# A transformer layer on one core: five engine programs written out call by call, in another order

### What does this kernel compute?

```python
x = x + attn(layernorm(x))          # x: (8, 256, 256)
x = x + ffn(layernorm(x))

# attn: qkv = x @ w_qkv + b_qkv; split by head into q, k, v
q = q * cos + rotate_half(q) * sin  # the same for k; tables by token
logits = einsum('bhqd,bhkd->bhqk', q, k) / 4
logits = where(tril, logits, -9e15)
attn = softmax(logits) @ v          # then @ w_o + b_o

# ffn: one linear layer, weights rounded to -1, 0, 1 times mean |w|
w_t = clip(round(w / (scale + 1e-10)), -1, 1)
ffn = x @ (w + (w_t * scale - w)).T + bias
```

### Which lines change?

Each engine's loop over turns is replaced by a list of calls, one for one, in an order that differs from turn to turn. Among the first batches the projection stands two to four score steps earlier against the scores of its batch than before, later at about the same place; GpSimd's sums of rope stand at other places among its causal selections. Waits that followed from the loop's order become arguments of the calls. All loads of inputs are issued before the first row move, and the moves of high and low parts are separate calls. Row i of part p of `qk_rows` lies at 3 i + p instead of 16 p + i. GpSimd no longer makes any low parts; VectorE makes all. ScalarE normalises, with a shift (minus mean times inverse deviation) that GpSimd makes, and copies the values; the bias of the values goes through `wo` into the output bias once. At the end there are more matmuls of zeros. The diff, cut:

```diff
+        v_bias = sb("v_bias", [P, C])
+        v_bias_cols = sb("v_bias_cols", [P, C, P])
+        shift = sb("shift", [P, T])
+        shift2 = sb("shift2", [P, T])
...
-            def late_loads():
-                sp.wait_ge(spare_made, 1)
-                for i in range(1, SLOTS):
-                    load_rows(i)
-                sp.dma_start(wo[:], w_o.rearrange("(c p) n -> p c n", p=P)).then_inc(w_in, 16)
-                sp.dma_start(wf[:], w_f.rearrange("(c p) n -> p c n", p=P)).then_inc(w_in, 16)
-                for i, b in enumerate((b_o, b_f)):
-                    sp.dma_start(linear_bias[:, i, :], row(b, D)).then_inc(linear_bias_in, 16)
-                for n in range(3, B):
-                    sp.dma_start(xs[:, n], x[n].rearrange("(t p) d -> p t d", p=P)).then_inc(x_in[3], 16)
-            def move_rows(z, r):
+            def move(z, r, part):
+                sp.dma_start(qk_rows[z % SLOTS][ROWS * r + part:ROWS * r + PROD:GROUPS].bitcast(F32),
+                             parts[:, r, MOVED[part], :].bitcast(F32)).then_inc(rows_in[z % SLOTS], 16)
+            def move_high(z, r):
                 wait(sp, high_made, 2 * z + r + 1)
                 wait(sp, scoret_done, FILLS * (z - SLOTS + 1))
-                for part, of in enumerate(MOVED):
-                    if part == 1:
-                        wait(sp, low_made[r], z + 1)
-                    at = ROWS * r + HD * part
-                    sp.dma_start(qk_rows[z % SLOTS][at:at + HD].bitcast(F32),
-                                 parts[:, r, of, :].bitcast(F32)).then_inc(rows_in[z % SLOTS], 16)
+                move(z, r, 0)
+            def move_low(z, r):
+                wait(sp, low_made[r], z + 1)
+                for part in range(1, GROUPS):
+                    move(z, r, part)
...
+            def load_x(n):
+                sp.dma_start(xs[:, n], x[n].rearrange("(t p) d -> p t d", p=P)).then_inc(x_in[min(n, 3)], 16)
+            load_x(0)
+            sp.dma_start(const[:, C_ID:C_COS], consts[:, C_ID:C_COS]).then_inc(consts_in, 16)
+            sp.dma_start(qk_bias[:], qk_b).then_inc(qk_bias_in, 16)
+            sp.dma_start(const[:, C_COS:C_END], consts[:, C_COS:C_END]).then_inc(tables_in, 16)
+            sp.dma_start(spare[:], const_rows.rearrange("r u w s -> (r u) (w s)")).then_inc(spare_in, 16)
+            load_x(1)
+            sp.dma_start(v_bias[:], v_b).then_inc(v_bias_in, 16)
+            load_x(2)
+            sp.dma_start(wo[:], w_o.rearrange("(c p) n -> p c n", p=P)).then_inc(w_in, 16)
+            sp.dma_start(wf[:], w_f.rearrange("(c p) n -> p c n", p=P)).then_inc(w_in, 16)
+            for i, b in enumerate((b_o, b_f)):
+                sp.dma_start(linear_bias[:, i, :], row(b, D)).then_inc(linear_bias_in, 16)
+            for n in range(3, B):
+                load_x(n)
             sp.wait_ge(spare_made, 1)
+            load_rows(1)
+            load_rows(2)
             load_rows(0)
-            for n in range(TURNS):
-                z, a, b, c, d = batches(n)
-                do(b, move_maxima)
-                do(z, move_rows, 0)
-                do(z, move_rows, 1)
-                if n == 0:
-                    late_loads()
-                do(d, store)
+            move_high(0, 0)
+            move_low(0, 0)
+            move_high(0, 1)
+            move_low(0, 1)
+            move_high(1, 0)
+            move_low(1, 0)
+            move_high(1, 1)
+            move_low(1, 1)
...
+            move_high(6, 0)
+            move_low(6, 0)
+            move_high(6, 1)
+            move_low(6, 1)
+            move_maxima(5)
+            store(2)
...
-            def inverse_deviation(dst, mv, var_sem, step_sem, made_sem, b):
+            def inverse_deviation(dst, mv, sh, var_sem, step_sem, made_sem, shift_sem, used_sem, b):
                 wait(pool, var_sem, b + 1)
+                wait(pool, used_sem, b)
                 nc.gpsimd.tensor_scalar(dst[:, 0], mv[:, :, 1], 1.0, EPS, ALU.mult, ALU.add).then_inc(step_sem, 1)
                 wait(pool, step_sem, b + 1)
                 nc.gpsimd.tensor_tensor(dst[:, 1], dst[:, 0], minus_half[:], ALU.pow).then_inc(made_sem, 1)
+                wait(pool, made_sem, b + 1)
+                for t in range(T):
+                    last = nc.gpsimd.tensor_scalar(sh[:, t:t + 1], mv[:, t, 0:1], dst[:, 1, t:t + 1], -1.0, ALU.mult, ALU.mult)
+                last.then_inc(shift_sem, 1)
...
+            add_bias(3)
+            deviation2(2)
+            causal(4, 0)
+            causal(4, 1)
+            causal(4, 2)
+            causal(4, 3)
+            rope_sum(7, pool, 0)
+            rope_sum(7, pool, 1)
+            causal(4, 4)
+            causal(4, 5)
+            add_bias2(3)
+            deviation2(3)
...
+            def normalise(dst, src, sh, rs, made):
+                for t in range(T):
+                    last = nc.scalar.activation(dst[:, t], src[t], ACT.Identity, bias=sh[:, t:t + 1], scale=rs[:, 1, t:t + 1])
+                last.then_inc(made, 1)
+            def first_normalise(y):
+                wait(act, shift_made, y + 1)
+                wait(act, xnt_ps, y)
+                normalise(xn, [xs[:, y, t, :] for t in range(T)], shift, rstd, xn_made)
+            def second_normalise(d):
+                wait(act, shift2_made, d + 1)
+                normalise(xn2, [x2[:, t] for t in range(T)], shift2, rstd2, xn2_made)
+            def v_copy(z):
+                wait(act, v_ps, z + 1)
+                wait(act, pv_done, G * (z - SLOTS + 1))
+                nc.scalar.copy(v[z % SLOTS][:, :, :, 0:HD],
+                               a1_ps[:].rearrange("p (t h d) -> p t h d", t=T, h=H)).then_inc(v_made, 1)
...
+            o_copy(3, 0)
+            exps(4, 0)
+            o_copy(3, 1)
+            exps(4, 1)
+            second_normalise(2)
+            exps(4, 2)
+            v_copy(6)
+            attn_t_copy(3)
+            exps(4, 3)
+            xn2_t_copy(2)
+            high_parts(7, 0)
+            max_t_copy(5)
+            exps(4, 4)
+            high_parts(7, 1)
+            o_copy(4, 0)
+            exps(4, 5)
+            exps(5, 0)
...
+            def value_bias():
+                dve.wait_ge(v_bias_in, 16)
+                nc.vector.tensor_copy(v_bias_cols[:], spread(v_bias[:], 2, P)).then_inc(v_cols_made, 1)
+            def add_value_bias():
+                dve.wait_ge(bias_ps, 1)
+                dve.wait_ge(linear_bias_in, 32)
+                nc.vector.tensor_tensor(linear_bias[:, 0], c_ps[:, 0:D], linear_bias[:, 0], ALU.add).then_inc(bias_made, 1)
...
+            rope_products(5, 0)
+            maxima(4, 0)
+            rope_products(5, 1)
+            maxima(4, 1)
+            low_parts(5, dve, 0)
+            output(0)
+            maxima(4, 2)
+            low_parts(5, dve, 1)
+            residual(1)
+            maxima(4, 3)
+            second_statistics(1)
+            maxima(4, 4)
+            xn_low(6)
+            maxima(4, 5)
+            normalise_attention(2, 0)
+            normalise_attention(2, 1)
+            maxima(5, 0)
+            split_maxima(4)
+            maxima(5, 1)
+            output(1)
...
+            def value_bias():
+                pe.wait_ge(v_cols_made, 1)
+                pe.wait_ge(w_in, 32)
+                for c in range(C):
+                    last = mm(c_ps[:, 0:D], v_bias_cols[:, c, :], wo[:, c, :], start=c == 0, stop=c == C - 1)
+                last.then_inc(bias_ps, 1)
...
-            def xn_transpose(y):
+            def xn_transpose(y, *after):
                 wait(pe, xn_made, y + 1)
                 if y == 0:
                     pe.wait_ge(consts_in, 16)
-                wait(pe, rope_mul, 2 * y)
-                wait(pe, attn_made, T * (y - 3))
+                if after:
+                    wait(pe, *after)
                 transposed(a0_ps, xn, xnt_ps)
...
-            def qk_project(z, s):
+            def qk_project(z, s, *after):
+                if after:
+                    wait(pe, *after)
                 if s == 0:
                     if z == 0:
                         pe.wait_ge(wl_made, C)
                     wait(pe, xnh_made, z + 1)
                     wait(pe, xnl_made, z + 1)
-                    wait(pe, v_made, z)
-                    wait(pe, maxt_made, z - 1)
...
-            def v_project(z):
-                wait(pe, rope_mul, 2 * z + 1)
+            def v_project(z, *after):
+                wait(pe, *after)
...
-            def maxima_transpose(b):
+            def maxima_transpose(b, *after):
+                wait(pe, *after)
                 wait(pe, max_split, b + 1)
-                wait(pe, v_made, min(b + 2, B))
...
-            def o_transpose(c):
+            def o_transpose(c, *after):
+                wait(pe, *after)
                 wait(pe, o_made[0], c + 1)
                 wait(pe, o_made[1], c + 1)
-                wait(pe, rope_mul, 2 * min(c + 4, B))
...
+            qk_project(0, 1, xnl_made, 1)
```

(400 more changed lines are left out.)

308 lines of the change are left out of this document (191 added, 117 removed).

### What did one profiled run look like?

The page is one execution under the profiler, slowest core; times in us unless marked ns, Lnnn a source line. Parts: engine busy times, 40 slices in busy tenths (PEclk is TensorE's granted clock), DMA queues, the critical chain, the costliest instruction groups (busy, mean ns, idle before and its releaser), DMA issues.

```text
span 347.9 us, 4743 instructions
## 1 busy us (share of the span) xinstructions
PE 222.9 (64%) x1833; PEld 166.8 (48%) x1834; DVE 191.6 (55%) x408; ACT 88.2 (25%) x164; POOL 112.9 (32%) x182
## 2 busy tenths in 40 slices
PE   5666440763597495928775686838693679678735
PEld 2554320652476364716654564626572447446523
DVE  3977561299429747483775558475547152714150
ACT  2110100031323232232323132322133223446200
POOL 2314001044304424270526134431327232446420
PEclk9958555595559579885989588967878668989896
DMA  7059996007600850059002920195005900001000
GB/s 251 19 90 120 167 159 103 7 2 113 68 6 3 121 60 8 0 88 125 4 2 43 127 47 3 27 108 76 6 2 91 120 4 2 32 6 33 0 30 30
DMA packets 15639, 20.02 MB, mean 58 GB/s; under 512 B 1384, under 2 KB 10856, under 8 KB 15616
## 3 DMA queue, kind: packets, MB, share of 16 engines
q1 hardware_dynamic: 15328, 18.93, 37.0%
q10 hardware_dynamic: 288, 0.79, 0.6%
HBM read 4.28 MB, written 2.10 MB: 18 GB/s over the span
## 4 chain that ended last, share of the span: by engine, by line
PE 34%; DMA 21%; DVE 18%; SPq 11%; POOL 6%; issue 6%; ACT 3%; POOLq 0%
DMA qk_rows<-parts 19%; PE pv_ps L842 9%; PE c_ps L861 7%; SPq L316 6%; DVE rope_s L578 5%; PE scoret_ps L818 4%; PE a_ps L755 4%; DVE neg_max L595 3%; SPq L305 3%; PE score_ps L793 3%; DVE xn L498 3%; PE a_ps L767 2%; DVE rope_c L575 2%; PE score_ps L787 2%; POOL parts L272 2%
## 5 line engine op out<-in xcount | busy, mean ns | idle before, releaser
L595 DVE TENSOR_REDUCE neg_max<-score_ps 128x2 f32<-128x512 f32 (+1 forms) x96 | 61.7, 683 | 80.6 <-PE score_ps L793 80.5
L358 POOL TENSOR_SCALAR_AFFINE_SELECT probs<-probs 128x256 f32<-128x256 f32 (+1 forms) x96 | 48.1, 513 | 132.9 <-ACT probs L445 131.1
L445 ACT ACTIVATE probs<-scoret_ps 128x512 f32<-128x512 f32 x96 | 52.1, 594 | 91.1 <-PE scoret_ps L818 90.9
L787 PE MATMUL score_ps<-tri_bf,ident_bf 64*128 64x128 bf16 (+1 forms) x96 | 19.0, 285 | 39.3 <-DMA qk_rows<-parts 20.0
L842 PE MATMUL pv_ps<-probs,v 128*32 128x128 f32 (+1 forms) x512 | 34.5, 429 | 0.0
L793 PE MATMUL score_ps<-qk_rows 51*128 51x128 f32 (+1 forms) x256 | 32.7, 363 | 0.0
L818 PE MATMUL scoret_ps<-qk_rows 53*128 53x256 f32 (+1 forms) x256 | 31.1, 347 | 1.5 <-ACT probs L445 0.9
L578 DVE SCALAR_TENSOR_TENSOR rope_s<-a_ps,qk_bias,const 64x256 f32<-64x256 f32 x64 | 31.0, 484 | 0.9
L711 PE MATMUL pv_ps<-const,attn 128*128 128x128 f32 x32 | 7.5, 379 | 35.9 <-DVE attn L613 35.9
L348 POOL TENSOR_SCALAR rstd<-mean_var 128x2 f32<-128x2 f32 x16 | 3.4, 214 | 78.6 <-DVE mean_var L507 78.4
L787 PEld LDWEIGHTS score_ps<-tri_bf,ident_bf 64*128 64x128 bf16 x96 | 6.4, 108 | 45.0 <-issue 19.9
(11 more groups left out here) (85 smaller groups left out, 391.3 us busy)
## 6 DMA issues: line engine op xcount, KB each, us to landing
qk_rows<-parts SPq DMA_DIRECT2D x48, 256.0 KB, 7.7
xs<-in_x SPq DMA_DIRECT2D x8, 256.0 KB, 12.3
out_y<-xs SPq DMA_DIRECT2D x8, 256.0 KB, 5.1
wqkv<-in_w_qkv ACTq DMA_DIRECT2D x2, 384.0 KB, 4.1
qk_rows<-spare_r SPq DMA_DIRECT2D x6, 80.0 KB
const<-in_consts SPq DMA_DIRECT2D x1, 256.0 KB, 4.6
wo<-in_w_o SPq DMA_DIRECT2D x1, 256.0 KB, 10.9
wf<-in_w_f SPq DMA_DIRECT2D x1, 256.0 KB, 16.3
```

The source lines that it names most:

```text
L358: nc.gpsimd.affine_select(out=blk, in_=blk, compare_op=ALU.is_ge, fill=0.0, base=0, pattern=[[0, blk.shape[1]], [1, P]], channel_multiplie ...
L445: nc.scalar.activation(probs[n // 6][:, n % 6, :], scoret_ps[n % 2][:], ACT.Exp, scale=HD ** -0.5).then_inc(exp_done, 1)
L595: nc.vector.tensor_reduce(neg_max[a % 2][:, t, r, pairs.start:pairs.stop], score_ps[r][:].rearrange("p (h k) -> p h k", k=keys), AX.X, ALU ...
L787: mm(diagonal, (ident_bf if i == r else swap_bf)[rows, :], tri_bf[rows, 0:len(pairs), :], start=i == 0, stop=False, skip_group_check=True)
```

### How long did it take before?

| | before |
|---|---|
| time, median of 3 | 348.97 us |
| profiled execution: its time, span | 349.6 us, 347.9 us |
| granted TensorE clock, mean | 0.769 |
| TensorE matmul busy | 222.9 us (64%) |
| VectorE busy | 191.6 us (55%) |
| GpSimd busy | 112.9 us (32%) |
| ScalarE busy | 88.2 us (25%) |
| chain that ended last, by engine | PE 34%, DMA 21%, DVE 18%, SP queue 11%, POOL 6% |
| most of it by line | transfer of `parts` into `qk_rows` 19% |

### Did it help?

Run time went down by 25.7%.

The changed kernel takes 259.68 us (median of 4 runs, 257.38 to 260.52) against 349.25 us before: a ratio of 0.743, interval 0.737 to 0.748. Lines of the page after: span, busy time of the engines, busy tenths and granted clock in 40 slices, and the chain by engine.

A forecast was written before the change was run, and what follows sets the result against it. The prediction took a loop of waits through all engines and the row transfer to bound the kernel's middle, then TensorE's order; 45 us from six turns and 7 us from the start gave 349 - 52 = 297 us, range 276 to 322.

The forecast's parts named there:

- the spacing: Rows of `qk_rows` three partitions apart: the prediction said they may shorten the row transfer a little, with no size given.
- The turn becomes 29.8 us, six turns give 45 us: Middle turns: TensorE's order sets the turn, 29.8 us in place of 37.3, 7.5 us less each, 45 us over six.
- one late stretch of 40 us: The stretch from 290 us before the change: TensorE busy 32.3 of 40 us at clock 0.91, taken for the new turn.
- the two factors of the sum: TensorE's granted clock of 0.91 and busy share of 32.3 of 40 us, used to forecast the new turn.
- The end: The part from batch 7's first scores on; the forecast sum held no term for it.
- 11.2 us pass between the last rope product and GpSimd's sum: In the middle loop, from 212.85 to 224.06 us: GpSimd's sum stands behind selections that wait for exponentials not yet made.
- The loop through the row transfer bounds the turn: Middle turns: waits run through score maxima, rope, sums, low parts and about 10.5 us of row transfer, 37.3 us a turn.
- The start: Before batch 1's scores: loads issued ahead of all row moves take about half of a 15.5 us wait, 7 us less.
- The way to the other side: Normalising and value copies between ScalarE's exponentials add 8 us a turn, about 353 us in all; chance of slower 0.06.

### Why was the prediction wrong: right direction, too much work in a turn, too small a stretch?

**The main cause.** The order of the calls. With normalising, value copy and low parts moved and the rows three apart, but the old loop over turns, the kernel took 314.8 us; the new order took it to 259.7 us, 55 of the 90 us. With adjacent rows in both, the order took it from 344.1 to 271.4 us, 73 us. (The new order here includes the earlier loads, the bias of the values through the output bias, which the kernels with the loop and the moved work left out, and the matmuls of zeros at the end. Up to batch 1's first scores the two kernels with rows apart differ by 0.8 us, and the new zeros run only in the last 17.4 us.) What it removes is mostly TensorE's idle time: over the whole span, gaps over 0.1 us between its matmuls add up to 94.6 us in the loop kernel with rows apart and 52.9 us in the changed one. Another 15.6 us are busy time (212.9 against 197.3 us), at a mean clock of 0.805 against 0.872.

**Which part did the rest.** The moved work alone, in the loop with adjacent rows, was worth 5.6 us (344.1 against 349.7 us); in the new order it was not taken back. Rows three apart, with the moved work in the loop, were worth another 29.3 us (344.1 to 314.8); in the new order, where the transfers of four of the eight batches are off the chain of waits, 11.7 us (271.4 to 259.7). The prediction gave the spacing a little of the transfer and no term of its own. It is more than the transfer. In one turn of the loop kernels, with adjacent rows TensorE sat idle 3.4 us for rows, and the projection behind the wait took 2.90 us at 1.2 GHz; with rows apart it sat idle 1.0 us, and the projection took 1.65 us at 2.4 GHz.

The Trainium skill, "TensorE: Matmul & The Clock Gate", section "HAM oscillation — how this bites in real kernels", says that a wait for a transfer can let the clock fall, so that each next block starts slow. The traces of the two loop kernels agree: 2.90 against 1.65 us for the same twelve matmuls.

The Trainium skill, "SBUF — State Buffer", section "Door 1: The DMA port swizzle", says that a transfer's bandwidth depends on how many of 16 ports its partitions reach. By its formula, as an estimate, 16 adjacent rows reach 4 ports and 16 rows three apart 8. The trace agrees in direction, not by a factor of two: at equal order the median transfer took 6.7 us in place of 7.7.

**"The turn becomes 29.8 us, six turns give 45 us."** This is the step that failed, and the term that was mis-sized is TensorE's work in a turn. The sum took it from one late stretch of 40 us, 26.4 us a turn, or 24.1 at a clock of 0.91. Over the six turns, from batch 1's first scores to batch 7's, TensorE was busy 144.7 us before, which is 24.1 a turn even at a clock of 0.77, since the first turns hold fewer matmuls than that stretch; after the change it was busy 117.6 us, 19.6 a turn at 0.87, as the new order also runs some fifty matmuls of these turns ahead of them or behind them. The busy share was right: 81% in the sum, 83% measured. So the turn became 19.6 / 0.83 = 23.7 us, not 29.8, and the six turns gave 73.1 us, not 45.

Nor was the clock far off: from batch 1's first scores to the end the changed kernel had 0.90 and a busy share of 83% (165.6 of 199.3 us). Reckoned afterwards, the two factors of the sum on all that follows batch 1's first scores before (TensorE busy 194.2 of 285.0 us at a clock of 0.79) give 194.2 x 0.79 / 0.91 / 0.81 = 208 us, 77 us less, and a total near 265 us with the 7 us of the start. That it was TensorE alone that set the turn did not hold: in the early turns 12.3 us of further work for VectorE put batch 4's first scores off by 10.2 us.

**The end was left out of the sum,** put at nothing without a reason. From batch 7's first scores on, the kernel took 69.8 us before and 57.0 us after, with TensorE busy 71% at a clock of 0.84 before and 84% at 0.96 after. In every kernel with the loop this part stayed at 70 to 74 us; in the new order it was 57 us, with either spacing. Against the loop kernel with rows apart (73.5 us), 15.9 of the 16.4 us were gained by the time the first of the new matmuls of zeros ran, so the order gave them.

**"11.2 us pass between the last rope product and GpSimd's sum."** A misreading. The product that ended at 212.85 us belonged to the first half of the channels; the second half's ended at 219.38 us and its sum began at 224.02, so the hold was 4.6 us. From the timelines of GpSimd and VectorE before, the sum of the first half, the last products of the second, and their sum:

```profile
216.38 1.27 POOL L266 TENSOR_TENSOR roped<-rope_c,rope_s 128x512 f32<-128x512 f32 x1
...
218.40 0.98 DVE L578 SCALAR_TENSOR_TENSOR rope_s<-a_ps,qk_bias,const 64x256 f32<-64x256 f32 x2
...
224.02 1.27 POOL L266 TENSOR_TENSOR roped<-rope_c,rope_s 128x512 f32<-128x512 f32 x1
```

Moving the sum ahead of the second selections, and the high parts ahead of the second exponentials, took the kernel before from 349.8 to 337.0 us and its turns from 37.3 to about 34 us: the hold was real and less than half as long as the prediction had it.

**The loop through the row transfer bounds the turn.** Right for the kernel before, but not the only such loop. With rows a turn earlier in the loop kernel, no matmul waited for rows in the middle, and the steady turns were still 30 us (318.8 us in all, 14 of it a longer start): a second path over the low parts to the normalising of attention held them. With the low parts behind that, and one rope sum earlier, it took 308.4 us, and 162.8 us for six turns. Both edits together took 19.1 us of the 39.7 us that the order takes from six turns. The rest, and the 16 us of the end, lie in the finer interleaving of calls, of which no single one was tried alone; which of them matter stays open.

**The start.** Loads issued ahead of the row moves were to halve the last, 15.5 us long transfer before batch 1's scores and give 7 us; the start became 6.8 us shorter. The transfer did shrink, to 8.1 us (9.3 with adjacent rows), and these scores waited for no rows any more. But the rows' low parts were ready 6.9 us later than before (43.9 against 37.1 us), so that the sizes agree partly by luck. Nor is it shown that the loads did it: in the loop with its late loads, rows apart alone brought these scores from 63.7 to 56.8 us; with adjacent rows the new order brought them to 58.0, and both together to 56.1.

**The way to the other side**, ScalarE's new work holding up exponentials, did not come: ScalarE is busy 43% after, and the moved work alone, in the loop, made the kernel 5.6 us faster.

### What carries over to other kernels?

Where every engine has idle time (here none was busy over 64%) and each runs a fixed loop over turns, a turn is the longest path through all programs, and taking one wait out exposes the next. Reorder all engines together. For the forecast, take the busy share and clock that the kernel reaches in its best stretch, but the work of the whole span that the order touches, the end included; here that would have given 265 us. A transfer on that path costs more than its time, because the matmuls behind the wait run at the lower clock: two microseconds of transfer were worth four a turn here (206.1 against 181.9 us for the six turns). In a chain of waits, check that the product and the sum it shows belong to the same half before calling the gap a hold.

### What did the runs show of the hardware?

Rows three partitions apart made the median transfer of 256 KB 6.7 us instead of 7.7 us at equal order; the prediction had put it at a little. The granted clock after idle time for rows counted beside the transfer: the same twelve matmuls 2.90 us behind a wait of 3.4 us, 1.65 us behind one of 1.0 us. 12.3 us of further VectorE work in stretches where it was busy about 90% put the scores behind it off by 10.2 us and cost 5.8 us in all.
